# Probabilities added on POOL and maxima in spread waves: two attention stages of a decoder kernel

## The chip, the cores and the metric

The kernel runs on one core of one Trainium2 chip. The metric is device time in microseconds of one execution, as the median of several runs. All data are float32.

## The reference

A decoder of four layers works on x of 32 sequences x 56 tokens x 128 channels, with a context of 32 x 1500 x 96. Twelve steps follow one another (self attention, cross attention and feed forward of each layer). Two of them matter here, for which the reference is, cut:

```python
# layer 0, cross attention: 4 heads, only the 32 largest scores of each row count
scores = jnp.einsum('bthd,bghd->bhtg', Q, K) / np.sqrt(DH)
topv, topi = jax.lax.top_k(scores, 32)
probs = jax.nn.softmax(topv, axis=-1)
attn_mean = jnp.zeros_like(scores).at[bi, hi, ti, topi].set(probs).mean(axis=1)
c_t = jnp.einsum('btg,bgd->btd', attn_mean, V)
...
# layer 2, cross attention: 16 heads of 8 channels, softmax over the 1500 context positions
att = jax.nn.softmax(jnp.einsum('blhd,bmhd->blmh', q, k) * scale, axis=2)
out = jnp.einsum('blmh,bmhd->blhd', att, v).reshape(b, l, d)
```

## The kernel before

The kernel keeps x in SBUF with channels on the partitions and runs the twelve steps one after the other, each as a block with one program per engine, joined by semaphores. Each engine works through its own instructions in order, so the order of the calls in a body is the order of the work; a wait in front of an instruction holds back all that stands behind it on that engine. over_pairs calls a body for each of the 32 sequences (batches), two per turn of a hardware loop (thirteen turns back), the first and last two written out; par picks one of two buffers.

**cross_attention16** (layer 2, lines 973 to 1224). For a batch, keys (L1054) and values (L1061) are made from the context columns by TensorE (PE) in PSUM banks 0 to 2 and copied to SBUF by ScalarE (L1153, L1158). POOL writes the queries masked by head (L1041). The row maxima come first: tops (L1074) makes the scores of three of 24 groups per wave, in banks 0 to 2; VectorE reads each wave (read_tops, L1192) before the next may be written, eight waves per batch; negate (L1197) combines them, rows (L1082) and a ScalarE copy (L1163) turn them into rows. Then the scores are made again, transposed, in six units of two 125-key tiles: scores (L1095, L1098, the second adds the negative maximum) fills banks 3 to 6, ScalarE takes the exponential of the unit (exps, L1169) into one of two buffers probs_t, and sums multiplies it with the values (L1109) and with ones (L1112, the denominators) into bank 7. VectorE reads bank 7, keeps each head's own block and divides (finish, L1204 to L1213). PE's body interleaves batch b's scores and sums with keys, values and the tops of batch b + 1: sums of the batch before, rows, keys, scores 0, values, scores 1, sums 0, tops 0, and then four times scores u, a tops, sums u - 1, a tops. One instruction of the source gives two passes in the profile, so 8 matmuls of sums are 16 rows.

**top_k_attention** (layer 0, lines 2014 to 2326). Two tiles of 112 rows (2 heads x 56 tokens) per batch. PE makes the scores (L2123), ScalarE copies them (L2195); VectorE's search finds candidates (20 maxima of 75 columns, L2282) and then the 32 largest (L2270, L2272). ScalarE counts with a sign (L2212) how many scores lie above the 32nd; if a count is off, decide runs an exact search for that tile inside an If. The exponentials (L2221) are masked by VectorE for tile 0 (L2308) and by POOL for tile 1 (L2102, L2103). finish inverts the sum (L2313) and writes join_norm, the averaging matrix divided by each row's sum (L2317). PE's means (L2137, 48 short passes) averages the heads, context_means (L2146) multiplies with the context, queries (L2113) prepares two batches ahead, and keep_clock (L2153) issues three matmuls whose result nobody reads. PE's order in a body: scores of tile 0, means, scores of tile 1, context_means, queries, keep_clock.

## Time and profile before

| | |
|---|---|
| median of 3 runs | 4740.14 us (4729.95 to 4744.83) |
| the profiled execution | 4740.81 us, its span 4739.0 us |
| PE busy | 3967.9 us, 84% |
| VectorE (DVE) busy | 2442.8 us, 52% |
| ScalarE (ACT) busy | 1845.9 us, 39% |
| POOL (GpSimd) busy | 719.1 us, 15% |
| mean granted TensorE clock | 0.897 of 2.4 GHz |

The rows below come from one profiled execution. A timeline row has the start in us from the span's beginning, the duration in us, the engine, the line, the operation, the tile written and the tiles read, the shape, the count (xN, neighbouring instructions merged) and in brackets how long the engine was idle before it and what ended that. PEld is the load of weights into PE, which runs beside its matmuls. Matmuls overlap, so the distance from one start to the next says more than a duration does.

### The profile page before, as it was taken

The page shows a single profiled execution, that of the slowest core. Times are in us where ns is not written, and L with a number is a line of the kernel's source. Part 1 is how long each engine was busy: PE and PEld are TensorE (multiplying, and loading weights), DVE is VectorE, ACT ScalarE, POOL GpSimd, SP SyncE. Part 2 cuts the span into 40 slices and gives each one's busy share as a digit, 9 for nine tenths or more (in the row PEclk, how much of TensorE's full clock was granted, in tenths as well). Part 3 has the DMA queues.
Part 4 walks back from the last instruction along what each step waited for, and adds up shares of the span by engine and source line. Part 5 has one row for each costly group of instructions (what it writes and reads, how often), then busy time and mean ns, then how long its engine had stood idle before and what let it go on. Part 6 is the DMA issues. An engine that isn't in the chain of part 4 may idle for free. (4 is left out here: it accounts for less than half of the span.)

```text
span 4739.0 us, 84131 instructions
## 1 busy us (share of the span) xinstructions
PE 3967.9 (84%) x31843; PEld 2529.2 (53%) x31843; DVE 2442.8 (52%) x5102; ACT 1845.9 (39%) x2784; POOL 719.1 (15%) x669
## 2 busy tenths in 40 slices
PE   6998983279889997978988999999999677876898
PEld 2776762135457775535544555556555444543565
DVE  4778886722455553239953444444444444554443
ACT  4554651134434433452212333333333345554433
POOL 0444440000110000006630000000000111220100
PEclk7887876689989998989988999999999889888899
DMA  1221210001013331100000000000000000000254
GB/s 54 59 60 55 63 50 0 0 30 61 15 47 89 87 84 47 55 20 1 1 17 16 17 17 17 17 17 21 18 16 7 8 7 7 0 7 4 62 151 112
DMA packets 51709, 167.20 MB, mean 35 GB/s; under 512 B 18842, under 2 KB 20701, under 8 KB 51341
## 3 DMA queue, kind: packets, MB, share of 16 engines
q1 hardware_dynamic: 51469, 163.69, 12.1%
q8 instruction: 189, 3.10, 0.3%
q14 instruction: 51, 0.42, 0.0%
HBM read 162.41 MB, written 1.22 MB: 35 GB/s over the span
## 5 line engine op out<-in xcount | busy, mean ns | idle before, releaser
L1192 DVE TENSOR_REDUCE max_parts<-ps 112x3 f32<-112x1500 f32 x256 | 440.6, 1721 | 591.7 <-PE ps L1074 591.7
L1169 ACT ACTIVATE probs_t<-ps 125x1792 f32<-125x1792 f32 x192 | 319.5, 1664 | 507.7 <-PE ps L1098 507.7
L1074 PE MATMUL ps<-keys_t,q_masked 32*112 32x500 f32 x1536 | 289.0, 638 | 70.3 <-DVE max_parts L1192 68.8
L1095 PE MATMUL ps<-q_masked,keys_t 32*125 32x224 f32 x3072 | 325.2, 361 | 2.7 <-ACT probs_t L1169 1.8
L1098 PE MATMUL ps<-neg_max_rows,ones 1*125 1x224 f32 x3072 | 284.2, 353 | 0.0
L806 PE MATMUL ps<-ctx_t,q_ctx 97*112 97x500 f32 (+1 forms) x576 | 266.5, 600 | 4.7 <-ACT q_ctx L889 2.8
L1435 ACT ACTIVATE hidden<-ps,expert_w 128x448 f32<-128x448 f32 x272 | 172.5, 634 | 240.6 <-PE ps L1406 217.6
L959 DVE TENSOR_REDUCE max_parts<-ps 112x1 f32<-112x500 f32 (+1 forms) x288 | 194.4, 675 | 118.6 <-PE ps L806 112.4
L1109 PE MATMUL ps<-probs_t,values 125*32 125x224 f32 x3072 | 226.0, 367 | 32.5 <-issue 32.3
L1095 PEld LDWEIGHTS ps<-q_masked,keys_t 32*125 32x125 f32 x3072 | 202.1, 182 | 71.3 <-issue 53.6
L2137 PEld LDWEIGHTS ps<-join_norm,exps 112*125 112x125 f32 x1536 | 215.3, 229 | 41.8 <-issue 41.8
L2137 PE MATMUL ps<-join_norm,exps 112*125 112x56 f32 x1536 | 217.0, 313 | 21.0 <-POOL exps L2103 11.0
L1406 PE MATMUL ps<-x_norm,expert_w 128*128 128x448 f32 x544 | 220.4, 550 | 16.7 <-DMA expert_w<-in_L1f_e 8.6
L838 PE MATMUL ps<-ctx_r,probs_t 125*112 125x97 f32 (+1 forms) x2304 | 232.2, 257 | 0.0
L2102 POOL TENSOR_SCALAR scores<-scores,top 112x1500 f32<-112x1500 f32 x32 | 178.1, 5565 | 354.0 <-DVEq L2306 354.0
L1041 POOL TENSOR_TENSOR q_masked<-work,heads 128x896 f32<-128x896 f32 x32 | 54.1, 1690 | 1122.3 <-PE ps L1054 1122.1
L1112 PE MATMUL ps<-probs_t,ones 125*32 125x224 f32 x3072 | 222.3, 362 | 0.0
L838 PEld LDWEIGHTS ps<-ctx_r,probs_t 125*112 125x112 f32 (+1 forms) x2304 | 220.9, 162 | 2.4
L2123 PE MATMUL ps<-ctx_t,q_ctx 97*112 97x500 f32 x384 | 213.7, 704 | 9.3 <-DMA ctx_t<-mask_bias 9.3
L1421 PE MATMUL ps<-hidden,expert_w 128*128 128x448 f32 x544 | 215.2, 539 | 0.0
L902 ACT COPY probs_t<-ps 125x448 f32<-125x448 f32 (+1 forms) x192 | 84.2, 471 | 318.3 <-PE ps L819 315.6
L1452 DVE SCALAR_TENSOR_TENSOR gated<-ps,expert_w,gate_rows 128x448 f32<-128x448 f32 x64 | 43.8, 684 | 313.0 <-PE ps L1421 313.0
(419 smaller groups left out, 7563.1 us busy)
## 6 DMA issues: line engine op xcount, KB each, us to landing
ctx_t<-in_ctx_t SPq DMA_DIRECT2D x96, 562.5 KB, 5.0
ctx_r<-in_ctx_r SPq DMA_DIRECT2D x96, 509.2 KB
ctx_cols<-in_ctx_t SPq DMA_DIRECT2D x32, 562.5 KB, 4.2
gate_rows<-gates_l SPq DMA_DIRECT2D x16, 896.0 KB, 5.4
ctx_r<-in_ctx_r SPq DMA_DIRECT2D x96, 59.1 KB
expert_w<-in_L0f_e SPq DMA_DIRECT2D x9, 514.5 KB, 3.7
expert_w<-in_L1f_e SPq DMA_DIRECT2D x8, 514.5 KB, 3.6
enc_ff<-in_L2f_ff SPq DMA_DIRECT2D x4, 514.5 KB, 3.4
```

The costliest lines, as they stand in the source:

```text
L806: pe.matmul(k.bank(c, 0, K3, p1=RT), qp[:, par, t * RT:(t + 1) * RT], cx.t[:, par, c * K3:(c + 1) * K3], start=True, stop=True).then_inc(s ...
L838: mm = pe.matmul(k.bank(SUM_BANK, 0, DA, p1=RT), pt[:, pb, kt, :], cx.r[:, cpar, kt, :], start=(kt == 0), stop=(kt == KT - 1))
L1074: mm = pe.matmul(k.bank(MAX_BANK + i % 3, 0, K3, p1=R), qm[group(g), par, at:at + R], kt[group(g), par, c * K3:(c + 1) * K3], start=True, ...
L1095: pe.matmul(k.bank(S_BANK + g, 256 * j, 256 * j + GS, p1=KW), kt[group(g), par, n * KW:(n + 1) * KW], qm[group(g), par, g * GS:(g + 1) * G ...
L1098: mm = pe.matmul(k.bank(S_BANK + g, 256 * j, 256 * j + GS, p1=KW), ones[32 * g:32 * g + 1, :], nrow[32 * g:32 * g + 1, par, :], start=Fals ...
L1109: pe.matmul(k.bank(P_BANK, 0, GS, p0=32 * g, p1=32 * g + 32), v[:, par, n, group(g)], pt[:, u % 2, g, j, :], start=(n == 0), stop=False)
L1112: mm = pe.matmul(k.bank(P_BANK, SUM_AT, SUM_AT + GS, p0=32 * g, p1=32 * g + 32), ones[0:KW, 0:32], pt[:, u % 2, g, j, :], start=False, sto ...
L1169: act.activation(pt[:, u % 2], score_banks(), ACT.Exp).then_inc(exp_done, 1)
L1192: dve.tensor_reduce(parts[:, par, 3 * w:3 * w + 3], k.ps[0:R, MAX_BANK:MAX_BANK + 3, 0:K3], AX.X, ALU.max).then_inc(tops_read, 1)
L1406: pe.matmul(k.bank(f), w1(par, f), k.xn[:, ch(c)], start=True, stop=True).then_inc(up_ready, 1)
L1421: mm = pe.matmul(k.bank(4 + c % 2), w2(par, f), hid[:, c % 2, f, :], start=(f == 0), stop=(f == FC - 1))
L2137: mm = pe.matmul(k.bank(6 + n // KB, (n % KB) * S, (n % KB + 1) * S, p1=KW), ex[:, par, t, n * KW:(n + 1) * KW], joinn[:, par, t, :], star ...
```

## The change

In cross_attention16 the ones matmuls leave sums. Instead POOL adds the probabilities of the six units of a batch (five adds of 125 x 1792 into added_probs) and PE multiplies the sum with ones once per batch (total). probs_t has three buffers instead of two. The last division moves from VectorE to POOL; VectorE's read-out stands between the reads of wave 1 and wave 2. The keys get banks 4 to 6, are made two batches ahead at the end of a body, and values stand between waves 1 and 2. The tops waves stand all over the body, some between two halves of a scores unit. POOL's mask of the queries is made a batch ahead. In top_k_attention the product join_norm moves from VectorE to ScalarE (joins, ahead of the second count), means is cut in two halves, around two more keep_clock matmuls and two of the three score chunks of tile 1. The diff, cut to its core (eight leading blanks of each line left out):

```diff
-    MAX_BANK, S_BANK, P_BANK = 0, 3, 7
+    ADDS = UNITS - 1
+    V_WAVE = 2
+    MAX_BANK, S_BANK, KEY_BANK, P_BANK = 0, 3, 4, 7
...
+pt = k.sb(st, "probs_t", [KW, 3, 4, 2, GS])
+added = k.sb(st, "added_probs", [KW, 4, 2, GS])
...
+        def mask_queries(b, par):
             if since(b, 2):
-                pool.wait_ge(k_ready, b + 1)
+                pool.wait_ge(scores_ready, (b - 1) * UNITS)
+                pool.sem_inc(pool_turns, 1)
             pool.tensor_tensor(qm[:, par].rearrange("p (h t) -> p h t", h=HEADS),
                                bcast(qf[:, cols(b)].rearrange("p (a t) -> p a t", a=1), 1, HEADS),
                                bcast(k.heads[:, :].rearrange("p (h a) -> p h a", a=1), 2, S),
                                ALU.mult).then_inc(q_masked, 1)
+            pool.wait_ge(q_masked, b + 1)
+
+        def add(b, u):
+            pool.wait_ge(exp_done, b * UNITS + (u + 1))
+            if u == 1 and since(b, 1):
+                pool.wait_ge(totalled, b)
+            before = pt[:, 0] if u == 1 else added[:, :, :, :]
+            pool.tensor_tensor(added[:, :, :, :], before, pt[:, u % 3], ALU.add).then_inc(units_added, 1)
+            pool.wait_ge(units_added, b * ADDS + u)
+
+        def divide(b):
+            pool.wait_ge(inverse_ready, b + 1)
+            pool.sem_inc(pool_turns, 1)
+            pool.tensor_tensor(of[:, cols(b)], num[:, :], den[:, :], ALU.mult).then_inc(divided, 1)
+            pool.wait_ge(divided, b + 1)
+
+        def body(i, par, b):
+            if more(b):
+                mask_queries(b + 1, 1 - par)
+            if since(b, 1):
+                add(b - 1, UNITS - 1)
+            for u in range(1, UNITS - 1):
+                add(b, u)
+                if u == 1 and since(b, 1):
+                    divide(b - 1)
+        mask_queries(0, 0)
         over_pairs(pool, body)
+        add(NB - 1, UNITS - 1)
+        divide(NB - 1)
 
     @block.tensor
     def _(pe):
-        def keys(b, par, loaded):
-            pe.wait_ge(ctx_in[par], loaded)
-            if since(b, 1):
-                pe.wait_ge(tops_read, b * WAVES)
-            for c in range(3):
...
+            if 2 in chunks:
+                mm.then_inc(k_ready, 1)
 
         def values(b, par):
-            pe.wait_ge(k_moved, b + 1)
+            pe.wait_ge(tops_read, b * WAVES + V_WAVE)
             for n in range(KT):
                 mm = pe.matmul(k.bank(MAX_BANK + n // 4, (n % 4) * D, (n % 4 + 1) * D, p1=KW),
...
+                pe.wait_ge(k_moved, b + 1)
+                pe.wait_ge(q_masked, b + 1)
+                if since(b, 1):
+                    pe.wait_ge(tops_read, b * WAVES)
+            elif w == V_WAVE:
                 pe.wait_ge(v_moved, b + 1)
-                pe.wait_ge(q_masked, b + 1)
             else:
                 pe.wait_ge(tops_read, b * WAVES + w)
             for i in range(3 * w, 3 * w + 3):
                                    start=True, stop=True)
             mm.then_inc(rows_ready, 1)
 
-        def scores(b, par, u):
+        def scores(b, par, u, halves=(0, 1)):
             if u == 0:
                 pe.wait_ge(rows_moved, b + 1)
-            else:
+                if more(b):
+                    pe.wait_ge(k_moved, b + 2)
+            elif 0 in halves:
                 pe.wait_ge(exp_done, b * UNITS + u)
...
                                    nrow[32 * g:32 * g + 1, par, :], start=False, stop=True)
-            mm.then_inc(scores_ready, 1)
-
-        def sums(b, par, u):
-            pe.wait_ge(exp_done, b * UNITS + (u + 1))
-            if u == 0 and since(b, 1):
-                pe.wait_ge(out_read, b)
-            for j in range(2):
+            if 1 in halves:
+                mm.then_inc(scores_ready, 1)
+
+        def sums(b, par, u, halves=(0, 1)):
+            if 0 in halves:
+                pe.wait_ge(exp_done, b * UNITS + (u + 1))
+                if u == 0 and since(b, 1):
+                    pe.wait_ge(out_read, b)
+            for j in halves:
                 n = 2 * u + j
                 for g in range(4):
-                    pe.matmul(k.bank(P_BANK, 0, GS, p0=32 * g, p1=32 * g + 32), v[:, par, n, group(g)],
-                              pt[:, u % 2, g, j, :], start=(n == 0), stop=False)
+                    mm = pe.matmul(k.bank(P_BANK, 0, GS, p0=32 * g, p1=32 * g + 32), v[:, par, n, group(g)],
+                                   pt[:, u % 3, g, j, :], start=(n == 0), stop=(n == KT - 1))
+            if 1 in halves:
+                mm.then_inc(summed, 1)
+
+        def total(b, par):
+            pe.wait_ge(units_added, b * ADDS + ADDS)
+            for j in range(2):
                 for g in range(4):
                     mm = pe.matmul(k.bank(P_BANK, SUM_AT, SUM_AT + GS, p0=32 * g, p1=32 * g + 32), ones[0:KW, 0:32],
-                                   pt[:, u % 2, g, j, :], start=False, stop=(n == KT - 1))
-            mm.then_inc(summed, 1)
+                                   added[:, g, j, :], start=(j == 0), stop=(j == 1))
+            mm.then_inc(totalled, 1)
 
         def body(i, par, b):
-            loaded = i * 16 + 16 if par == 0 else i * 16 + 32
-            if since(b, 1):
-                sums(b - 1, 1 - par, UNITS - 1)
+            other = 1 - par
             rows(b, par)
             if more(b):
-                keys(b + 1, 1 - par, loaded)
+                tops(b + 1, other, 0)
             scores(b, par, 0)
             if more(b):
-                values(b + 1, 1 - par)
+                tops(b + 1, other, 1)
+            if since(b, 1):
+                total(b - 1, other)
             scores(b, par, 1)
+            if more(b):
+                values(b + 1, other)
             sums(b, par, 0)
+            scores(b, par, 2)
             if more(b):
-                tops(b + 1, 1 - par, 0)
-            for u in range(2, UNITS):
-                scores(b, par, u)
-                if more(b):
-                    tops(b + 1, 1 - par, 2 * u - 3)
-                sums(b, par, u - 1)
-                if more(b) and u < UNITS - 1:
-                    tops(b + 1, 1 - par, 2 * u - 2)
-        pe.wait_ge(filled, 3)
+                tops(b + 1, other, 2)
+            sums(b, par, 1)
+            scores(b, par, 3, (0,))
+            if more(b):
+                tops(b + 1, other, 3)
+            scores(b, par, 3, (1,))
+            sums(b, par, 2)
+            if more(b):
+                tops(b + 1, other, 4)
+            scores(b, par, 4)
+            if more(b):
+                tops(b + 1, other, 5)
+            sums(b, par, 3)
+            scores(b, par, 5, (0,))
+            if more(b):
+                tops(b + 1, other, 6)
+            scores(b, par, 5, (1,))
+            sums(b, par, 4)
+            if more(b):
+                tops(b + 1, other, 7)
+            if before(b, 2):
+                keys(b + 2, par, i * 16 + 32, range(3))
+            sums(b, par, 5)
...
-            if since(b, 1) or u >= 2:
-                act.wait_ge(summed, b * UNITS + (u - 1))
-            act.activation(pt[:, u % 2], score_banks(), ACT.Exp).then_inc(exp_done, 1)
+            if since(b, 1) or u >= 3:
+                act.wait_ge(summed, b * UNITS + (u - 2))
+                act.wait_ge(units_added, b * ADDS + (-2, -1, 0, 1, 1, 2)[u])
+            act.activation(pt[:, u % 3], score_banks(), ACT.Exp).then_inc(exp_done, 1)
 
         def body(i, par, b):
             move_rows(b, par)
-            if more(b):
-                move_keys(b + 1, 1 - par)
-            exps(b, 0)
-            if more(b):
-                move_values(b + 1, 1 - par)
-            for u in range(1, UNITS):
+            for u in range(UNITS):
                 exps(b, u)
+                if u == 1 and more(b):
+                    move_values(b + 1, 1 - par)
+            if before(b, 2):
+                move_keys(b + 2, par)
...
-        def finish(b):
-            dve.wait_ge(summed, b * UNITS + UNITS)
+        def read_out(b):
+            dve.wait_ge(totalled, b + 1)
...
+
+        def finish(b):
+            if since(b, 1):
+                dve.wait_ge(divided, b)
             own(dve.tensor_reduce(num[:, :], own_out[:, :, :].rearrange("p h t -> p t h"), AX.X, ALU.add))
             own(dve.tensor_reduce(den[:, :], own_sum[:, :, :].rearrange("p h t -> p t h"), AX.X, ALU.add))
-            own(dve.reciprocal(den[:, :], den[:, :]))
-            own(dve.tensor_tensor(of[:, cols(b)], num[:, :], den[:, :], ALU.mult))
+            dve.reciprocal(den[:, :], den[:, :]).then_inc(inverse_ready, 1)
 
         def body(i, par, b):
             own.restart()
-            if since(b, 1):
-                finish(b - 1)
+            for w in range(WAVES):
+                if w == 2 and since(b, 1):
+                    read_out(b - 1)
+                if w == V_WAVE and since(b, 1):
+                    finish(b - 1)
+                if more(b):
+                    read_tops(b + 1, 1 - par, w)
             if more(b):
-                for w in range(WAVES):
-                    read_tops(b + 1, 1 - par, w)
                 negate(b + 1, 1 - par)
...
-        def means(b, par, made):
-            for t in range(2):
-                pe.wait_ge(probs_ready[t], b + 1)
-            pe.wait_ge(join_ready, b + 1)
-
-            pe.wait_ge(qp_moved, made)
-            if since(b, 1):
-                pe.wait_ge(cm_moved, b)
-            for n in range(KT):
+            if 2 in chunks:
+                mm.then_inc(scores_ready, 1)
+
+        def means(b, par, made, tiles):
+            if 0 in tiles:
+                for t in range(2):
+                    pe.wait_ge(probs_ready[t], b + 1)
+                pe.wait_ge(join_ready, b * 2 + 2)
+
+                pe.wait_ge(qp_moved, made)
+                if since(b, 1):
+                    pe.wait_ge(cm_moved, b)
+            for n in tiles:
                 for t in range(2):
                     mm = pe.matmul(k.bank(6 + n // KB, (n % KB) * S, (n % KB + 1) * S, p1=KW),
                                    ex[:, par, t, n * KW:(n + 1) * KW], joinn[:, par, t, :], start=(t == 0),
                                    stop=(t == 1))
-            mm.then_inc(am_ready, 1)
+            if KT - 1 in tiles:
+                mm.then_inc(am_ready, 1)
...
             if ahead(b, 1):
                 scores(b + 1, 0, 1 - par, coming)
+            made = (b + 2) if ahead(b, 1) else NB
             if since(b, 2):
-                means(b - 2, par, (b + 2) if ahead(b, 1) else NB)
+                means(b - 2, par, made, range(KT // 2))
+                keep_clock(2)
             if ahead(b, 1):
-                scores(b + 1, 1, 1 - par, coming)
+                scores(b + 1, 1, 1 - par, coming, range(2))
+            if since(b, 2):
+                means(b - 2, par, made, range(KT // 2, KT))
+            if ahead(b, 1):
+                scores(b + 1, 1, 1 - par, coming, range(2, 3))
             if since(b, 2):
                 context_means(b - 2, par, i * 32)
             if ahead(b, 2):
                 queries(b + 2, par)
             if since(b, 2):
-                keep_clock(b - 2)
+                pe.wait_ge(cm_moved, b - 1)
+                keep_clock(3)
 
         pe.wait_ge(heads_split, 1)
         pe.wait_ge(ones_set, 1)
...
+            act.wait_ge(rc_ready, b + 1)
+            if since(b, 2):
+                act.wait_ge(am_ready, b - 1)
+            for t in range(2):
+                act.mul(joinn[:, par, t, :], join[:, :], rc[:, par, t:t + 1]).then_inc(join_ready, 1)
 
         def body(i, par, b):
             if since(b, 1):
                 move_qp(b + 2, par)
             if ahead(b, 1):
                 move_scores(b + 1, 0, 1 - par)
+            if since(b, 1):
+                joins(b - 1, 1 - par)
             count(b, 1, par)
+        act.wait_ge(join_in, 16)
         move_qp(0, 0)
         move_qp(1, 1)
         move_scores(0, 0, 0)
...
             own(dve.reciprocal(rc[:, par, :], totals[:, par, :, 0]))
-
-            if since(b, 2):
-                dve.wait_ge(am_ready, b - 1)
-            dve.tensor_tensor(joinn[:, par, :, :], bcast(join[:, :].rearrange("p (a t) -> p a t", a=1), 1, 2),
-                              bcast(rc[:, par, :].rearrange("p (a t) -> p a t", t=1), 2, S),
-                              ALU.mult).then_inc(join_ready, 1)
+            dve.sem_inc(rc_ready, 1)
 
         def body(i, par, b):
             own.restart()
```

## Rows read from the trace of the kernel before

**Rows 1.** Windows: busy us of PE, PEld, DVE, ACT, POOL; then clock, DMA, GB/s.
```profile
106.00:720.00 614.00, 558.40 (x2985) 408.19 (x2984) 488.52 (x2088) 336.17 (x558) 283.06 (x64) 0.81 0.21 56
2488.00:3710.00 1222.00, 1112.59 (x15268) 702.73 (x15266) 529.61 (x481) 418.91 (x286) 50.69 (x30) 0.97 0.06 16
```

**Rows 2.** Timeline, cross_attention16: start, length, engine, line, operation [idle before].
```profile
3006.82 0.57 PE L1082 MATMUL ps<-ident,neg_max 112*32 112x112 f32 x16
...
3007.32 2.78 PE L1054 MATMUL ps<-ctx_cols,wk_turned 97*128 97x500 f32 x6
...
3011.76 2.88 PE L1061 MATMUL ps<-xa_wv,ctx_cols 97*125 97x128 f32 x24
...
3014.58 0.66 PE L1095 MATMUL ps<-q_masked,keys_t 32*125 32x224 f32 x8
...
3014.68 1.44 ACT L1158 COPY values<-ps 125x1536 f32<-125x1536 f32 x1 [1.04 <-PE ps L1061]
...
3016.31 0.59 PE L1109 MATMUL ps<-probs_t,values 125*32 125x224 f32 x8
...
3017.96 0.68 PE L1074 MATMUL ps<-keys_t,q_masked 32*112 32x500 f32 x3
```

**Rows 3.** Timeline behind it: two waves of maxima.
```profile
3020.65 1.67 ACT L1169 ACTIVATE probs_t<-ps 125x1792 f32<-125x1792 f32 x1 [2.54 <-PE ps L1098]
...
3020.89 1.10 PE L1074 MATMUL ps<-keys_t,q_masked 32*112 32x500 f32 x6 [0.31 <-DVE max_parts L1192]
...
3021.92 0.59 PE L1109 MATMUL ps<-probs_t,values 125*32 125x224 f32 x8
...
3022.05 1.72 DVE L1192 TENSOR_REDUCE max_parts<-ps 112x3 f32<-112x1500 f32 x1 [1.21 <-PE ps L1074]
...
3023.82 0.68 PE L1074 MATMUL ps<-keys_t,q_masked 32*112 32x500 f32 x3 [0.18 <-DVE max_parts L1192]
```

**Rows 4.** Timeline: a turn of the PE loop, and two neg_max.
```profile
2968.06 0.98 PE L1109 MATMUL ps<-probs_t,values 125*32 125x224 f32 x8 [2.37 <-issue]
...
3005.65 0.18 DVE L1197 TENSOR_REDUCE neg_max<-max_parts 112x8 f32<-112x24 f32 x1
...
3041.40 0.18 DVE L1197 TENSOR_REDUCE neg_max<-max_parts 112x8 f32<-112x24 f32 x1
```

**Rows 5.** Source line 1197: ns min/median/max, first and last start.
```profile
L1197 DVE TENSOR_REDUCE neg_max<-max_parts x32: 179/181/182, 2517.2 to 3677.3; 112x8 f32<-112x24 f32 x32
```

**Rows 6.** Groups by line, POOL: busy us, mean ns, idle before.
```profile
L2103 POOL TENSOR_TENSOR exps<-exps,scores 112x1500 f32<-112x1500 f32 x32 | 107.6, 3362 | 2.7
...
L1850 POOL TENSOR_TENSOR q_products<-state,work 128x256 f32<-128x256 f32 x112 | 72.4, 646 | 12.1 <-PE ps L1884 10.3 <-DVE state L1941 1.8
...
L1041 POOL TENSOR_TENSOR q_masked<-work,heads 128x896 f32<-128x896 f32 x32 | 54.1, 1690 | 1122.3 <-PE ps L1054 1122.1
```

**Rows 7.** Timeline of delta_rnn, VectorE beside POOL.
```profile
2132.30 1.15 POOL L1842 TENSOR_TENSOR faded<-state,work 128x256 f32<-128x256 f32 x1 [12.29 <-DVE state L1941]
...
2132.86 0.68 DVE L1933 TENSOR_TENSOR updates<-ps,rnn_keys 128x512 f32<-128x512 f32 x1
```

**Rows 8.** Timeline of top_k_attention around two join_norm.
```profile
402.96 3.36 POOL L2103 TENSOR_TENSOR exps<-exps,scores 112x1500 f32<-112x1500 f32 x1
...
404.87 1.59 DVE L2317 TENSOR_TENSOR join_norm<-join,recip 112x112 f32<-112x112 f32 x1
...
422.39 1.68 DVE L2317 TENSOR_TENSOR join_norm<-join,recip 112x112 f32<-112x112 f32 x1
```

**Rows 9.** Timeline of top_k_attention: the first scores matmuls of two PE rounds.
```profile
140.10 2.68 PE L2123 MATMUL ps<-ctx_t,q_ctx 97*112 97x500 f32 x6
...
155.07 2.68 PE L2123 MATMUL ps<-ctx_t,q_ctx 97*112 97x500 f32 x6
```

**Rows 10.** Timeline of top_k_attention: a means that had to wait.
```profile
346.25 10.32 PE L2137 MATMUL ps<-join_norm,exps 112*125 112x56 f32 x48 [2.38 <-DVE join_norm L2317]
```

**Rows 11.** Source line 2313, recip.
```profile
L2313 DVE RECIPROCAL recip<-totals x32: 165/166/168, 118.7 to 719.3; 112x2 f32<-112x2 f32 x32
```

63 lines of the change are left out of this document (34 added, 29 removed).

## The prediction

> **What bounds the kernel now.** I read the busy time by stretches first [rows 1]. The two functions that the diff touches fill two stretches: top_k_attention, some 614 us, with the granted clock at 0.81 (so TensorE falls to its lower level of 1.2 GHz again and again), and cross_attention16, some 1220 us, at 0.97 and with PE busy for 91% of it. Nothing else changes, so the rest of the 4740.8 us of the profiled run stays (2 us of it lie outside the span of 4739.0; the median of the runs, 4740.1, is the same time, and I sum against 4740.8).
>
> In cross_attention16 the timeline gives a batch as a chain of PE steps, each worth the distance to the next start [rows 2]: rows 0.50, keys and scores 0 together 4.44, values 2.82, scores 1.73, sums 1.65. So keys alone are 2.71. From there the maxima pace it [rows 3]: a wave of tops starts at 3020.89, VectorE reads it from 3022.05 for 1.72, and the next wave starts at 3023.82. That is a round trip of 2.93 us, and PE idles 0.31 and 0.18 at its ends: four times two waves are 23.5 us in which PE has only 21 us of work, 4 x (2.62 + 1.03 + 1.65). A tops wave alone is 1.03, tops with scores behind it 2.62 (3017.96 to just before the exponentials at 3020.65), since they overlap a little. The step from one neg_max to the next is 35.75 us, 3005.65 to 3041.40 [rows 4]; over all 31 steps it is (3677.3 - 2517.2)/31 = 37.42 [rows 5], as 13 turns of the PE loop cost 2.6 to 4.4 us each (2.37 us of idle that the profile calls issue, at times with slow matmuls behind it) and the first step 5.5.
>
> In top_k_attention the quickest steps are 17.5 us, join_norm to join_norm [rows 8], and VectorE fills them: two searches, the mask, join_norm. When PE runs through at 2.4 GHz its own round is shorter, 140.10 to 155.07, 14.97 us [rows 9]. It then catches up, waits (2.38 us for join_norm), and falls to 1.2 GHz: one means then takes 10.3 us [rows 10], two thirds of a full round, and VectorE then waits for PE. By the starts of recip the mean step is (719.3 - 118.7)/31 = 19.37 [rows 11]: 58 us above 31 times 17.5, of which some 33 belong to two batches that run the exact search and 25 to these falls.
>
> **cross_attention16, step by step.** Removed: the ones matmuls of L1112, two of four groups in each sums. A sums falls from 1.65 to half and its fill, 0.88: six are 4.6 us less per batch. Added: total, two groups, 0.88. PE gains 3.7 us, if it can use them. Moved: values from between scores to between waves 1 and 2, keys to the batch's end, three waves to its front; so the round trip of 2.93 runs beside all of the batch. I walk a steady batch, at 2.4 GHz, from the start of rows at 0:
> rows to 0.50; tops 0 and scores 0 to 3.12; tops 1 must wait for the read of wave 0, 0.50 + 2.93 = 3.43, to 4.46; total to 5.34; scores 1 (exponential 0 ran 3.2 to 4.9) to 7.07; values to 9.89; sums 0 to 10.77; scores 2 to 12.50; tops 2 (values copied from 9.99 for 1.44 [rows 2], 11.5, no wait) to 13.53; sums 1 to 14.41; half of scores 3 to 15.28; tops 3 at 15.43; other half to 17.28; sums 2 to 18.16; tops 4 at 18.36 and scores 4 to 20.98; tops 5 at 21.29 to 22.32; sums 3, half of scores 5 to 24.07; tops 6 at 24.22, other half to 26.07; sums 4 to 26.95; tops 7 at 27.15 to 28.18; keys (exponential 5 ended at 27.8) to 30.89; sums 5 to 31.65.
> The step is 31.65 instead of 35.75, 4.10 less. What is late next is again the round trip: waves 2 to 7 are 2.93 apart, with PE idle for 0.15 to 0.31 at each, 1.3 in all. neg_max is ready at 30.3, before rows; ScalarE copies the keys (some 1.4 us, as the values) until 0.75 and the rows until 1.15 of the next batch, before scores 0 at 1.5. Its exponentials wait for no buffer.
>
> **The new work on POOL.** Five adds of 125x1792 per batch are not in the trace. The nearest rows are POOL's two-stream products: 3362 ns for 1500 elements and 646 ns for 256 [rows 6], a line that gives 4.0 us at 1792. The form with a repeated operand, 1690 for 896, gives 3.4 as lower end; POOL's compare, 5.5 us for 1500, gives 6.6 as upper end. I take 4.0, the same form. A batch is 5 x 4.0 + 1.7 for the mask + 0.3 for the divide = 22 of 31.65 us. The tight place is the end: exponential 3 is done at 19.06, and add 3, add 4, the mask and add 5 queue behind it on POOL to 19.06 + 12 + 1.7 = 32.8, where total wants it at 31.65 + 4.46 = 36.1 and the mask, done at 28.8, is wanted by tops 0 at 32.15. So adds cost nothing up to (36.1 - 19.06 - 1.7)/3 = 5.1 us each. Behind a late add would stand total, so all of PE. Division goes to POOL too; VectorE reads out and inverts between waves 1 and 2, where the walk leaves it free from 6.3 to 13.7.
> Do the adds and VectorE disturb each other? A VectorE product of PSUM and SBUF ran 0.68 us in the midst of a POOL product of 1.15 [rows 7], as it does alone; read-out has that form, the maxima read PSUM only. I cost this at nothing; the price if wrong is up to one add, 4 us, for each of two read-outs, of which 7 us are covered.
> The Trainium skill, SBUF — State Buffer, "Who interferes with whom", states that a DVE instruction with two SBUF inputs and a GpSimd instruction that reads SBUF exclude each other, the later one waiting in full. By that rule the new VectorE code of this stage has no such instruction and the cost stays nothing; read as any two-input instruction it would cost 1 us a batch, 31 us.
>
> 31 steps x 4.10 = 127 us. The loop turns stay as they are (a PE loop of the same kind). The last batch has no maxima and a unit there takes about 3.5 us, so POOL's adds at 4.0 become the bound, and add 5, total and the POOL divide stand alone at the end: 5 us back. Net 122.
>
> **top_k_attention.** join_norm leaves VectorE. It takes 1.59 and 1.68 us for 112x112; the first, 404.87, ends 0.14 us after POOL's product of 402.96 (3.36) [rows 8], so it mostly waits for POOL. VectorE's step becomes 17.5 - 1.7 = 15.9. ScalarE gets two products of 112x56: between nothing and the 1.44 of its values copy each, and with 56 columns beside 1536 I take 0.2; they stand ahead of the sign of the second tile, which it delays by some 0.6; that sign is wanted half a step later. PE gets two keep_clock matmuls in the midst of means: three of scores with 500 columns each take 2.68 [rows 9], so two of 388 take 1.4. PE's round is 14.97 + 1.4 = 16.35 at 2.4 GHz, now longer than VectorE's. PE should therefore rarely wait, and rarely fall. Gain in an ordinary step 17.5 - 16.35 = 1.15, over 29 steps 33 us; of the 25 us of falls I count half, 12. Net 45; ends 0 and 70.
> The Trainium skill, TensorE: Matmul & The Clock Gate, states that activity releases the throttle and idling brings it back; the fall behind 2.38 us of waiting agrees [rows 10]. By the page a PE that never waits never falls, and the stage would gain 33 + 25 = 58 us, 13 more than I sum.
>
> **Sum.** 4740.8 - 122 - 45 = 4574, say 4575.
>
> **Rivals.**
> **A,** top-k gains nothing (0.18): PE, now the longest chain at 16.3 and 1.4 us longer, still falls to 1.2 GHz in the light means matmuls, where every lost microsecond now shows: 4740.8 - 122 = 4619, to 4650 if the walk is 1 us off too. For it: PE at 1.2 GHz takes over 20 us a round. Against it: the new matmuls stand just where it falls.
> **B,** POOL becomes the bound (0.10): an add at the compare's rate, 6.6 us, gives 33 + 2 = 35.2 a batch, so 0.5 x 31 = 17 less 5, and with 45: about 4684. Against it: 3362 ns is nearly constant over 32 runs.
> **C,** slower (0.05): POOL's adds run at half rate through contention, as the POOL product beside a two-SBUF VectorE product takes 1.15 instead of 0.65 [rows 6, 7]. 8 us each are 42 us a batch: 31 x 6.3 + 5 - 45 = 155 more, 4896. It decides from 5a + 2 = 35.75 + 40/31, an add of 7.0 us. Against it: nothing on VectorE here reads SBUF twice.
> **D,** the change does less than it says (0.05): a wait that I didn't see, as of total in front of scores 1, eats the PE time, the round trip stays as the bound and both stages stay as they are, within 10 us of 4740.
>
> **How the numbers follow.** The forecast case, both stages gaining, has 0.62: its own range is 4525 (step of 31.0, top-k 70) to 4640 (step of 33, top-k 15). The range of 8 in 10 goes to 4655, so as to take in A; B, C and D are left out. A measurement of this kernel tells about 0.3%, 14 us, from no change. Faster by more: 0.62 + 0.18 + 0.10 and a part of D, 0.91; within: 0.04; slower: 0.05.
>
> **What would show it.** In the changed profile: the mean of POOL's added_probs row at 4.0 us; neg_max starts 31.65 apart, with tops waves 2 to 7 at 2.93; sums with half the passes; no PE wait for added_probs; recip starts about 16.4 apart, a granted clock near 1.0 in that stretch, and no VectorE wait for scores above 1 us. I am wrong if the adds take over 5.1 us, if PE idles ahead of total, if the loop turns cost much more than 3.5 us each, or if means still shows passes at half clock in most batches.

## The result and the profile after

| | before | changed |
|---|---|---|
| median | 4735.05 us (4725.24 to 4744.83, 4 runs) | 4520.24 us (4518.71 to 4523.56, 4 runs) |
| profiled execution, span | 4740.81, 4739.0 us | 4518.71, 4516.9 us |
| PE, VectorE busy | 3967.9, 2442.8 us | 3809.9, 2384.6 us |
| ScalarE, POOL busy | 1845.9, 719.1 us | 1859.9, 1362.4 us |
| mean granted clock | 0.897 | 0.914 |

The ratio is 0.955, with a 95% interval of 0.953 to 0.957: 215 us faster by the medians, 222.1 by the two spans. The forecast was 4575, with a range of 4525 to 4655.

The windows of the two stages in the changed kernel (busy us of PE, PEld, DVE, ACT, POOL; clock, DMA share, GB/s), beside [rows 1]:

```profile
106.00:672.00 566.00, 525.82 (x3109) 374.68 (x3108) 439.84 (x2059) 353.84 (x623) 281.17 (x63) 0.94 0.22 61
2440.00:3490.00 1050.00, 994.51 (x12686) 605.57 (x12684) 514.01 (x441) 417.55 (x287) 695.17 (x221) 0.97 0.06 17
```

top_k_attention now has a clock of 0.94 where it had 0.81, and cross_attention16 has PE busy for 95% of its time where it was 91%. The source lines of recip and neg_max, against [rows 11] and [rows 5], put the time in its places:

```profile
L2406 DVE RECIPROCAL recip<-totals x32: 166/166/168, 119.5 to 670.8; 112x2 f32<-112x2 f32 x32
...
L1262 DVE TENSOR_REDUCE neg_max<-max_parts x32: 180/180/181, 2466.2 to 3456.7; 112x8 f32<-112x24 f32 x32
```

recip: 551.3 us from first to last, 600.6 before, 49.3 saved. neg_max: 990.5 us, 1160.1 before, 169.6 saved. What lies between and around them is 3.2 us shorter. Together 222.1.

A part of the 3.2 us hides two larger ones. From the last neg_max to the first matmul behind cross_attention16 (L222, the projection of its output) it is 30.3 us before and 40.1 now, so the last batch is 9.8 us longer. And from there to the end, where the change touches nothing, it is 1031.4 us before and 1020.1 now, 11.3 shorter. The windows of the last batch, before and after:

```profile
3677.30:3707.60 30.30, 24.07 (x432) 15.89 (x421) 5.32 (x13) 10.33 (x7) 0.00 (x0) 0.94 0.01 2
```

```profile
3456.70:3496.80 40.10, 32.57 (x337) 19.83 (x337) 4.87 (x11) 10.33 (x7) 22.33 (x8) 0.57 0.01 1
```

Two exponentials of it and the wait for the last addition, in the changed kernel:

```profile
3476.05 1.66 ACT L1234 ACTIVATE probs_t<-ps 125x1792 f32<-125x1792 f32 x1 [3.48 <-PE ps L1133]
...
3481.20 1.67 ACT L1234 ACTIVATE probs_t<-ps 125x1792 f32<-125x1792 f32 x1 [3.48 <-PE ps L1133]
...
3492.17 0.98 PE L1155 MATMUL ps<-added_probs,ones 125*32 125x224 f32 x16 [2.43 <-POOL added_probs L1051]
```

A unit takes 5.15 us there in place of 3.58, at a granted clock of 0.57 in place of 0.94.

The timeline of a steady batch in cross_attention16:

```profile
3008.29 2.78 PE L1082 MATMUL ps<-ctx_cols,wk_turned 97*128 97x500 f32 x6
...
3009.57 3.99 POOL L1051 TENSOR_TENSOR added_probs<-added_probs,probs_t 125x1792 f32<-125x1792 f32 x1 [0.16 <-POOL q_masked L1040]
...
3010.17 0.18 DVE L1262 TENSOR_REDUCE neg_max<-max_parts 112x8 f32<-112x24 f32 x1
...
3011.11 1.41 ACT L1217 COPY keys_t<-ps 128x1500 f32<-128x1500 f32 x1 [3.10 <-PE ps L1082]
...
3012.66 0.68 PE L1107 MATMUL ps<-keys_t,q_masked 32*112 32x500 f32 x3 [0.30 <-ACT keys_t L1217]
...
3016.61 0.96 PE L1155 MATMUL ps<-added_probs,ones 125*32 125x224 f32 x16
...
3042.07 0.18 DVE L1262 TENSOR_REDUCE neg_max<-max_parts 112x8 f32<-112x24 f32 x1
```

Two things are to be seen. The step is 31.90 us, 3010.17 to 3042.07 [rows 4 had 35.75], 0.25 more than the forecast of 31.65. The first wave of tops waits 0.30 us for ScalarE's copy of the keys, done at 3012.5, which the forecast had left out. And the last addition ends at 3013.56, 3.0 us before PE asks for it at 3016.61, so POOL is hidden. The groups of POOL, busy us and mean ns:

```profile
L1051 POOL TENSOR_TENSOR added_probs<-added_probs,probs_t 125x1792 f32<-125x1792 f32 x128 | 509.7, 3982 | 56.7 <-ACT probs_t L1234 47.2 <-POOL q_masked L1040 4.7 <-POOL added_probs L1051 4.4
L1051 POOL TENSOR_TENSOR added_probs<-probs_t 125x1792 f32<-125x1792 f32 x32 | 127.5, 3985 | 292.8 <-ACT probs_t L1234 292.8
```

An addition takes 3.98 us, as forecast.

What the forecast didn't have: **all** steps are 31.90, those over a turn of PE's loop too (one step, the first, is 33.70). Before, 13 turns cost 46.2 us (their steps were 38.3 to 40.1 us long) and the first step 5.5. Below, "a turn" is a step of neg_max that holds a jump back of PE's loop. Another row of the two pages changes with it, the DMA queue that brings PE's instructions (packets, MB, share of 16 engines). That it is PE's is shown by thin_shift26 below, which changes PE's code alone and takes it from 184 packets to 68. Before:

```profile
q8 instruction: 189, 3.10, 0.3%
```

After:

```profile
q8 instruction: 68, 1.11, 0.1%
```

In the DMA view of 2700 to 3300 us, the middle of cross_attention16, the kernel before has this row:

```profile
q8 instruction: 72, 1.18, 0.8%
```

That is a packet every 8 us. The same view of the changed kernel has no such row. The loop of the changed kernel is no longer fetched again in each turn. The experiments are mostly about why.

### The profile page after: what moved, and what is told of

Its sections match the earlier page's. It is cut to its first block and busy times, and to the rows that moved or that the text cites. A ratio compares the mean times of both kernels' runs of the same rounds, so it can differ in the third digit from the quotient of the medians.

```text
span 4516.9 us, 80079 instructions
## 1 busy us (share of the span) xinstructions
PE 3809.9 (84%) x29403; PEld 2392.3 (53%) x29403; DVE 2384.6 (53%) x5038; ACT 1859.9 (41%) x2848; POOL 1362.4 (30%) x860
## 3 DMA queue, kind: packets, MB, share of 16 engines
q8 instruction: 68, 1.11, 0.1%
## 5 line engine op out<-in xcount | busy, mean ns | idle before, releaser
L1051 POOL TENSOR_TENSOR added_probs<-added_probs,probs_t 125x1792 f32<-125x1792 f32 x128 | 509.7, 3982 | 56.7 <-ACT probs_t L1234 47.2
L1130 PE MATMUL ps<-q_masked,keys_t 32*125 32x224 f32 x3072 | 302.0, 375 | 3.0 <-ACT neg_max_rows L1227 0.5
L1133 PE MATMUL ps<-neg_max_rows,ones 1*125 1x224 f32 x3072 | 265.4, 356 | 0.0
L1914 POOL TENSOR_TENSOR faded<-state,work 128x256 f32<-128x256 f32 x112 | 125.5, 1121 | 446.6 <-issue 353.1
L1130 PEld LDWEIGHTS ps<-q_masked,keys_t 32*125 32x125 f32 x3072 | 174.3, 185 | 97.3 <-issue 49.6
L1051 POOL TENSOR_TENSOR added_probs<-probs_t 125x1792 f32<-125x1792 f32 x32 | 127.5, 3985 | 292.8 <-ACT probs_t L1234 292.8
L2212 PEld LDWEIGHTS ps<-join_norm,exps 112*125 112x125 f32 x1536 | 188.2, 200 | 41.7 <-issue 40.9
L2375 DVE MAX8 candidates<-scores 112x8 f32<-112x75 f32 x1280 | 182.7, 223 | 26.7 <-issue 17.1
```

The source lines that it names most:

```text
L1051: pool.tensor_tensor(added[:, :, :, :], before, pt[:, u % 3], ALU.add).then_inc(units_added, 1)
L1130: pe.matmul(k.bank(S_BANK + g, 256 * j, 256 * j + GS, p1=KW), kt[group(g), par, n * KW:(n + 1) * KW], qm[group(g), par, g * GS:(g + 1) * G ...
L1133: mm = pe.matmul(k.bank(S_BANK + g, 256 * j, 256 * j + GS, p1=KW), ones[32 * g:32 * g + 1, :], nrow[32 * g:32 * g + 1, par, :], start=Fals ...
L2212: mm = pe.matmul(k.bank(6 + n // KB, (n % KB) * S, (n % KB + 1) * S, p1=KW), ex[:, par, t, n * KW:(n + 1) * KW], joinn[:, par, t, :], star ...
```

## The experiments

**First four: which part of the change frees the turns?** One matmul of the source is four instructions of PE (in the changed kernel, 256 ones matmuls of total give 512 rows of PEld and 512 of PE). A turn of the loop, two batches, has 478 matmuls before and 398 in the changed kernel. Theory S is the size alone; the rivals are the order of the work around the turn (theory P of the first three expectations), and top-k.

thin_before: the kernel before, with the ones matmuls for the first key tile alone, so that its denominators leave out eleven of the twelve tiles.

```diff
-                        for g in range(4):
+                        for g in range(4 if n == 0 else 0):
                             mm = pe.matmul(k.bank(P_BANK, SUM_AT, SUM_AT + GS, p0=32 * g, p1=32 * g + 32), ones[0:KW, 0:32],
```

> The kernel before with the ones matmuls of cross_attention16 left out except those of the first key tile (so its denominators are incomplete); nothing else is changed. Theory S (size): the cost of a turn of the PE loop, 2.6 to 4.4 us in the kernel before and nothing in the changed one, hangs on the number of matmuls in the loop, 478 per turn before (239 per batch), 398 changed, 302 here; so the 13 turns cost nothing here, and all long steps of neg_max are alike. Theory P (place): it hangs on what stands around the turn, and a sums right behind it stays exposed, so the turns still cost some 46 us. Both: the round trip of 2.93 us per wave still holds the middle of a batch, so of the 4.2 us of matmuls only those of sums 0 and sums 5 are won, 1.5 us: steps of 34.2 instead of 35.75. S: 4735 - 46 - 31 x 1.5 = 4642. P: 4688.

It took 4765.64 us (4748.67 to 4819.33, 10 runs), ratio 1.0066, interval 1.0029 to 1.0103. (The expectation miscounts: a turn has 390 matmuls.) Inside a turn the step was 34.46 us, 1.29 less than before, as expected. But the turns took 41.7 to 47.9 us, 7 to 13 each, and ate all of it. So fewer matmuls than in the changed kernel, and yet its turns aren't free. Size alone isn't the answer. Its source line of neg_max and the instruction queue of its page:

```profile
L1197 DVE TENSOR_REDUCE neg_max<-max_parts x32: 179/181/182, 2516.8 to 3721.2; 112x8 f32<-112x24 f32 x32
```

```profile
q8 instruction: 184, 3.01, 0.3%
```

spread_only: the changed kernel with the ones matmuls back in each sums and without additions and total.

```diff
+                        for g in range(4):
+                            mm = pe.matmul(k.bank(P_BANK, SUM_AT, SUM_AT + GS, p0=32 * g, p1=32 * g + 32), ones[0:KW, 0:32],
+                                           pt[:, u % 3, g, j, :], start=False, stop=(n == KT - 1))
...
-                    if since(b, 1):
-                        total(b - 1, other)
```

> The changed kernel with the ones matmuls back in every sums; POOL's adds and total are gone, all of the new order stays. Matmuls per turn of the PE loop are 478 again. The walk of a batch gets 6 x 0.77 - 0.88 = 3.7 us more PE work, of which the idle time at the waves (0.15 to 0.31 each) takes up 1.3: steps of 34.3, between 33.9 and 35.6. Theory S: the turns cost 2.6 to 4.4 us again, 46 in all: 4520 + 31 x 2.4 + 46 = 4640. Theory P: no turn cost, as sums and rows stand around the turn as in the changed kernel: 4594.

4753.63 us (4735.7 to 4763.65), ratio 1.0016, 0.9996 to 1.0035: no change to before. The steady step was 34.73 us, but all 13 turns took 42.5 to 46.0, and three steps between them 38.0 to 39.6. With thin_before this gives a square of steady steps: 35.75 before, 34.46 with fewer matmuls in the old order, 34.73 with the new order alone, 31.90 with both. Either part alone brings some 1 to 1.3 us, both 3.85: in the old order the round trip of the maxima [rows 3] keeps most of what fewer matmuls free (PE is busy 29.2 us of a steady step in place of 33.8, and idle 5.2 in place of 2.0), and in the new order the ones matmuls fill what the spread frees (busy 33.7 of 34.7).

pad40: the changed kernel with 40 matmuls of one element at the end of each batch, so 478 a turn again.

```diff
                     sums(b, par, 5)
+                    for _ in range(40):
+                        pe.matmul(k.bank(P_BANK, 511, 512, p1=1), ones[0:1, 0:1], ones[0:1, 0:1], start=True, stop=True)
```

> The changed kernel with 40 matmuls of one element at the end of each batch in cross_attention16, so that a turn of the PE loop has 478 matmuls, as in the kernel before; order, waits and all other work stay. They lengthen each step of neg_max by some 3 to 6 us, alike for all. Theory S: besides this every second step (those with a turn) is 2.6 to 4.4 us longer than its neighbour. Theory P: the steps are all alike.

4750.29 us (4741.88 to 4778.84, 5 runs), ratio 1.0019. Steady step 33.73, turns 38.9 to 46.9, with 202 packets. The added matmuls themselves account for 31 x 1.83 = 57 us of the 230. Of the rest, 130 us lie in the 13 turns by its trace and 42 in five steps between them, of 38 to 49 us; what lengthened those five no run shows.

topk_old: the changed kernel with top_k_attention as before.

> The changed kernel with top_k_attention as before; only cross_attention16 is changed against the kernel before. If the two parts add up, 4735 less 170 = 4565, so that top_k_attention is worth 49 us of the 219; its starts of recip again run 17.5 at the quickest and 19.4 on average.

4583.01 us (4566.82 to 4595.49), ratio 0.9643, 0.9614 to 0.9673. Steps of 31.90 at every turn; recip ran from 117.4 to 719.5, 50.8 us longer than in the changed kernel. In its profiled execution, the slowest of its four, the first step of cross_attention16 took 48.0 instead of 33.7 us, at a granted clock of 0.61 instead of 0.96; what took the clock down there stays open. The turns don't hang on top-k.

**Then: is it the place of the loop?** Counted in blocks of 256 instructions (the size is the Trainium skill's, cited below; a packet of the queue carries 16.4 KB), the body of the loop is 7.6 blocks long before and 6.4 in the changed kernel; how many blocks it touches depends on where it begins. Theory P from here on: the turns are free if all the touched blocks stay loaded. thin_before's body (6.25) begins elsewhere than that of the changed kernel, since there is other code ahead of it. Put nothing but a few matmuls of one element ahead of the first batch, and leave the body alone:

```diff
+                for _ in range(26):
+                    pe.matmul(k.bank(P_BANK, 511, 512, p1=1), ones[0:1, 0:1], ones[0:1, 0:1], start=True, stop=True)
                 over_pairs(pe, body)
```

thin_shift26 is thin_before with 26 of them:

> The kernel before, with the ones matmuls for the first key tile of a batch alone (leaves the other key tiles out of the probability sums, as thin_before did), and with 26 matmuls of one element on PE just ahead of the first batch of cross_attention16. The loop body and all the code inside it is that of thin_before; it only begins 104 instructions (0.41 of a fetched block of 256) later. Theory P (place): a loop turn costs nothing when the blocks that the loop touches all stay loaded, and how many it touches depends on where it begins in a block; thin_before's loop, 6.25 blocks long, touches one block too many, and this shift mends it. Then all 31 steps of neg_max stand 34.5 us apart, the turns with them, their total is about 1068 (thin_before: 1204), the instruction queue of PE carries some 70 packets in place of 184, and the time is about 4630 us. Theory Q (what the loop does, not where it stands: for instance the missing waits or the order of before): the turns keep their 42 to 48 us, and the time is 4765 us as that of thin_before.

4645.65 us (4636.88 to 4668.63), ratio 0.9785, 0.9749 to 0.9822. The steps are 34.46 to 34.55 throughout, but for the first. The source line of neg_max, and from the page the instruction queue:

```profile
L1199 DVE TENSOR_REDUCE neg_max<-max_parts x32: 179/180/181, 2524.1 to 3595.6; 112x8 f32<-112x24 f32 x32
```

```profile
q8 instruction: 68, 1.11, 0.1%
```

1071.5 us, 133 less than thin_before (1204.4), for 26 matmuls that do nothing. after_shift38 is the other way round, the changed kernel with 38 of them:

> The changed kernel with 38 matmuls of one element on PE just ahead of the first batch of cross_attention16, so that its loop begins 152 instructions (0.59 of a block) later; the loop is the same, 6.39 blocks long. Theory P (place): the loop now touches one block more than stays loaded, and its 13 turns cost 7 to 13 us again: steps of 31.9 us inside and 39 to 45 at the turns, a total of 1080 to 1160 in place of 990.5, more than 100 packets on PE's instruction queue in place of 68, and 4610 to 4690 us. Theory Q (the size or the order of the loop decides alone): steps of 31.9 us throughout and 4520 us, 2 us more at most for the added matmuls.

4692.48 us (4683.68 to 4697.58), ratio 0.9886, 0.9851 to 0.9921: 172 us slower than the changed kernel. The same two rows:

```profile
L1264 DVE TENSOR_REDUCE neg_max<-max_parts x32: 180/180/182, 2464.4 to 3630.1; 112x8 f32<-112x24 f32 x32
```

```profile
q8 instruction: 185, 3.03, 0.3%
```

Steps of 31.90 inside, turns of 41.0 to 46.4, one 52.8; 1165.7 us in all. Its timeline shows what a turn costs (idle time before the instruction in brackets):

```profile
2678.44 0.58 PE L1115 MATMUL ps<-ident,neg_max 112*32 112x112 f32 x12 [3.06 <-issue]
2681.62 0.59 PE L1115 MATMUL ps<-ident,neg_max 112*32 112x112 f32 x4 [2.61 <-issue]
...
2693.68 5.48 PE L1090 MATMUL ps<-xa_wv,ctx_cols 97*125 97x128 f32 x24
```

The two neg_max around that turn:

```profile
2673.59 0.18 DVE L1264 TENSOR_REDUCE neg_max<-max_parts 112x8 f32<-112x24 f32 x1
...
2719.30 0.18 DVE L1264 TENSOR_REDUCE neg_max<-max_parts 112x8 f32<-112x24 f32 x1
```

And its windows behind that point:

```profile
2682.00:2700.00 18.00, 18.00 (x136) 13.27 (x132) 5.75 (x7) 4.47 (x4) 3.99 (x2) 0.51 0.01 2
2700.00:2755.00 55.00, 50.94 (x656) 29.79 (x648) 26.73 (x21) 21.80 (x15) 39.80 (x13) 1.00 0.08 23
```

PE idles 5.7 us at issue, in two pieces; nothing that the profile shows holds it. Then the granted clock is 0.51 for 18 us, the level of 1.2 GHz, and the values take 5.48 us where they take 2.89 in the changed kernel. This turn is (2719.30 - 2673.59) - 31.90 = 13.8 us long: 5.7 of idle and 8 of half clock. So the idle is the smaller part. The clock goes with what the other kernels paid as well: the kernel before, with a shorter idle (2.37 us [rows 4]), paid only 3.6 us a turn, and its clock mostly held, 0.99 over 2700 to 3300 us, where spread_only had 0.89. The windows of the two:

```profile
2700.00:3300.00 600.00, 551.76 (x7640) 351.20 (x7637) 264.19 (x240) 210.88 (x144) 27.04 (x16) 0.99 0.06 17
```

```profile
2700.00:3300.00 600.00, 568.05 (x7205) 376.07 (x7198) 244.65 (x211) 198.64 (x136) 29.87 (x30) 0.89 0.06 16
```

The Trainium skill, Runtime: NRT & Kernel Launch, Instruction fetch mechanics, says that an engine's instruction memory is a FIFO filled in blocks of 256 instructions (16 KiB), 2048 instructions for PE, and that a taken branch to a target outside of the current window of two blocks forces a fetch before execution goes on. The packets here are of that size (1.11 MB in 68), and the idle at the turn with packets on the queue agrees. The window of two blocks does not: the changed kernel jumps back over 6.39 blocks without a packet in 600 us, and the measurement decides.

after_shift64 moves the loop by 64 matmuls, exactly 256 instructions. If only the place in a block counts, it must be free again:

> The changed kernel with 64 matmuls of one element on PE just ahead of the first batch of cross_attention16: its loop begins 256 instructions, exactly one fetched block, later, so at the same place in a block as in the changed kernel. Theory P (place in the block): steps of 31.9 us at every turn again, a total of 991 us, 69 packets on PE's instruction queue and 4520 to 4525 us. Theory Q (any work put ahead of the loop, or its distance, is what brought the turns back in after_shift38): turns of 41 to 46 us and about 4690 us.

4539.78 us (4527.07 to 4545.44), ratio 0.9569, 0.9537 to 0.9600. 31.90 at every turn, 69 packets. The median is some 20 us above that of the changed kernel. In its profiled execution (4545.44) 6 us more lie ahead of the first neg_max, 7 in the first step (40.9 in place of 33.7) and 13 behind the last, and none in the turns. I expected no more than 5. The first step had a granted clock of 0.84 in place of 0.96, and nearly all of the 13 lie behind cross_attention16, in 1032.9 us that were 1020.1 in the changed kernel and 1031.4 before. Code ahead of and behind the loop has moved by whole blocks, so the place in a block doesn't explain it; what does stays open. With no cost in the turns, the distance, or work ahead of the loop, is ruled out as the cause.

pad20 asks whether anything under 2048 instructions stays loaded. It is pad40 with 20 in place of 40, a body of 1796 instructions:

> The changed kernel with 20 matmuls of one element at the end of each batch of cross_attention16, 438 in a loop turn, whose body is then 1796 instructions (7.02 blocks) long in place of 1636 (6.39). Theory P: a body of over 7 blocks touches 8 wherever it begins, so it never stays loaded: steps of 32.8 us inside (pad40 had 33.7 for twice as many), 41 to 46 us at the 13 turns, some 185 packets and 4690 to 4730 us. Theory S (anything below 2048 instructions stays loaded): steps of 32.8 us throughout, a total of 1019, 70 packets, 4548 us.

4721.96 us (4705.45 to 4757.19, 8 runs), ratio 0.9968. Steady step 32.74, turns 42.7 to 53.7, 187 packets. It does not stay.

In a table; "start" is my count of PE's compiled instructions up to the body, in blocks of 256, without the whole blocks. The true start is off by a constant that the trace doesn't give.

| kernel | body, blocks | start | packets | cost of a turn |
|---|---|---|---|---|
| changed, adds_twice | 6.39 | .45 | 68 | 0 (adds_twice 0.2 us) |
| kc1 | 6.39 | .39 | 68 | 0 |
| topk_old, order_old, kc0 | 6.39 | .32 | 68 | 0 |
| after_shift64 | 6.39 | .45 | 69 | 0 |
| thin_shift26 | 6.25 | .54 | 68 | 0 |
| thin_before | 6.25 | .14 | 184 | 7 to 13 us |
| after_shift38 | 6.39 | .04 | 185 | 9 to 21 us |
| pad20 | 7.02 | .07 | 187 | 10 to 21 us |
| pad40 | 7.64 | .70 | 202 | 5 to 13 us |
| spread_only | 7.63 | .82 | 202 | 8 to 11 us |
| before | 7.62 | .39 | 189 | 2.6 to 4.4 us |

With any constant from 0.68 to 0.86 added, all the bodies that touch seven blocks are free and all that touch more are not. That rule fits every kernel, but it is inferred from these rows; what was shown directly is that the place decides.

The packets of a single turn bear the rule out, with the same constant. With it before, thin_before, after_shift38 and pad20 touch eight blocks, and pad40 and spread_only nine. The first four bring exactly 9 packets in each turn, the other two exactly 10, and the free kernels none once the loop is loaded. The DMA view of one turn, before (3005.65 to 3079.82 us) and spread_only (2974.54 to 3055.23):

```profile
q8 instruction: 9, 0.15, 0.8%
```

```profile
q8 instruction: 10, 0.16, 0.8%
```

By this count all the blocks that a body touches, and one more, are fetched again in a turn, also where the body is only 6.25 blocks long.

**What POOL's slack is worth.** adds_twice has two of the five additions done twice:

```diff
+                    if u in (2, 3):
+                        pool.tensor_tensor(spare[:, :, :, :], before, pt[:, u % 3], ALU.add)
                     pool.tensor_tensor(added[:, :, :, :], before, pt[:, u % 3], ALU.add).then_inc(units_added, 1)
```

> The changed kernel, where POOL does the additions of unit 2 and of unit 3 twice (the first time into a buffer that nobody reads), 6 additions... in all 7 of 4.0 us a batch in place of 5. By the changed kernel's timeline one more addition would be nearly hidden (the last one would end at 3017.0, and PE's total asks for it at 3016.6); with both, the last one ends at 3020.8 and the mask of the queries at 3016.7, where PE's first search for the maxima asks for it at 3012.7: 4.1 to 4.2 us late in each batch. Theory R (the additions cost nothing up to that slack and one for one beyond): steps of 36.0 us, 31 x 4.1 = 127 us more, 4650 us. Rival: POOL's additions also slow VectorE or the exponentials down where they run beside them, so that the loss is above 180 us; or PE is the bound in other places too and hides half of it, 4585 us.

4919.29 us (4915.48 and 4923.1), ratio 1.0368, 1.0324 to 1.0413: 399 us more, where theory R gave 127. The timeline has the lateness about where it was expected, but the steps are 44.3 to 44.5 us. PE in the timeline, and the window behind it:

```profile
3001.69 1.18 PE L1110 MATMUL ps<-keys_t,q_masked 32*112 32x500 f32 x3 [4.97 <-POOL q_masked L1041]
```

```profile
3000.00:3010.00 10.00, 8.31 (x64) 4.83 (x64) 3.33 (x2) 1.66 (x1) 5.37 (x2) 0.50 0.00 0
3010.00:3020.00 10.00, 10.00 (x77) 8.37 (x78) 2.42 (x6) 2.92 (x2) 4.26 (x2) 0.53 0.02 4
3020.00:3030.00 10.00, 9.68 (x146) 6.26 (x146) 4.99 (x3) 3.52 (x4) 6.51 (x2) 1.00 0.19 54
```

PE waits 4.97 us for the mask of the queries, which stands behind the additions on POOL, and then runs at 0.50 until about 3018. A step is 12.5 us longer: 5 of waiting and 7.5 of half clock. The place of the wait was read rightly, its length at 4.1 us, and its price at a third. The loss is above the 180 us by which the expectation would know its rival, and yet the rival falls: the additions were 3.96 to 3.99 us here as well, VectorE's maxima 1.72 and the exponentials 1.66, as in the kernel before.

**What works in top_k_attention.** order_old keeps the joins on ScalarE, but gives PE the order of before:

```diff
-                        means(b - 2, par, made, range(KT // 2))
-                        keep_clock(2)
+                        means(b - 2, par, made, range(KT))
...
-                        scores(b + 1, 1, 1 - par, coming, range(2))
-                    if since(b, 2):
-                        means(b - 2, par, made, range(KT // 2, KT))
-                    if ahead(b, 1):
-                        scores(b + 1, 1, 1 - par, coming, range(2, 3))
+                        scores(b + 1, 1, 1 - par, coming)
```

> The changed kernel, where PE in top_k_attention has the order of before again (the second scores behind all of the means, no keep_clock between them), while the joins stay where the change put them. In topk_old all of the function was as before, and recip went from 551 to 600 us with 14 us more at the start of cross_attention16. Theory T (the new order of PE is what brings the gain, since the scores fill the wait for the probabilities): recip takes 590 to 600 us here as well, and the time is 4560 to 4583 us. Rival (the joins, one less wait for VectorE ahead of the means, bring it): 550 to 565 us and 4520 to 4535 us.

4564.31 us (4548.64 to 4574.45), ratio 0.9632, 0.9592 to 0.9671. recip took 589.0 us (118.0 to 707.0). So the joins alone bring 13.1 us (602.1 to 589.0) and the order of PE 37.7 (589.0 to 551.3). kc0 keeps the new order, without its two keep_clock matmuls; kc1 has one of them:

```diff
-                        keep_clock(2)
```

> The changed kernel without the two matmuls of keep_clock between the halves of the means (kc1 had one of them and took 4523 us, as the changed kernel). If they do nothing for the clock in this place: 4520 us, recip 551 us. If PE's clock needs them: the rows of PE in a round stand at twice their duration in part, recip goes towards 600 us and the time above 4550 us.

> The changed kernel with one matmul of keep_clock in top_k_attention in place of two, each about 0.5 us of PE before the second half of the means. Where PE's clock has no need of them and PE ends each step, 31 x 0.2 to 0.5 us are saved: 4505 to 4515 us. Rival: the engine waits for VectorE there, so nothing changes: 4520 us. It also begins the loop of cross_attention16 16 instructions (0.06 of a block) earlier; by theory P that is too little to change its turns, which stay at 31.9 us.

kc0: 4576.85 us (4559.35 and 4594.34), ratio 0.9656; recip 590.5 us, all of the order's gain gone. kc1: 4522.97 us (4520.12 to 4544.06), ratio 0.9546, 0.9506 to 0.9585; recip 554.7 us. One of the two does the work, and to leave out the other gains nothing. The timeline of kc0 shows a fall, and the windows around it the clock:

```profile
345.16 3.19 PE L2196 MATMUL ps<-ctx_t,q_ctx 97*112 97x500 f32 x4 [0.56 <-ACT scores L2276]
...
348.15 5.12 PE L2212 MATMUL ps<-join_norm,exps 112*125 112x56 f32 x24
```

```profile
330.00:345.00 15.00, 14.53 (x97) 10.55 (x95) 11.65 (x62) 10.95 (x20) 8.89 (x2) 1.00 0.28 78
345.00:363.00 18.00, 17.84 (x68) 13.56 (x69) 10.26 (x50) 7.61 (x17) 8.97 (x2) 0.53 0.22 65
```

0.56 us of waiting, with the light passes of means around it, stands ahead of 18 us at 0.53. In the changed kernel the clock is 1.00 over 300 to 400 us.

No run came out below the changed kernel. In the steady batch of cross_attention16 little is left, as PE is idle for 1.3 us of 31.9. No run tried the last batch, where the lower clock costs some 6 us (25.7 us from the first exponential to the last, 19.3 before).

## Why the prediction was right or wrong

By its sum 167 us were to be saved in the profiled execution; 222.1 were. Term by term, forecast and measured:

| term | forecast | measured |
|---|---|---|
| steady step of cross_attention16, 31 x | 4.10, so 127 | 3.85, so 119.4 |
| loop turns and first step | 0 | 50.2 |
| last batch, up to L222 | -5 | -9.8 |
| top_k_attention | 45 | 49.3 |
| the steps behind cross_attention16, which the change doesn't touch | 0 | 11.3 |
| the rest | 0 | 1.7 |

Without the turns the sum would have been 5 us off, 167 and 171.9, and that is luck in part: the walk was 7.6 us too high and the last batch 4.8 too cheap, top-k 4.3 too low, and the last two rows, 13 us, lie outside the work that the forecast was about.

**The step that failed** is "The loop turns stay as they are (a PE loop of the same kind)". They cost 46.2 us before and nothing after (the first step went from 5.5 to 1.8 us over the steady one). The rows had shown the cost as idle time at issue [rows 4], with no engine and no transfer behind it, and I took it for a property of the loop. It belongs to the loop's length and place: with 80 fewer matmuls a turn and a favourable start, PE's loop isn't fetched again. Nor was the direction given: after_shift38 has the same work and turns of 13 us, 172 us slower. The range, which ended 5 us above the measured 4520, had no term for this on either side, though the instruction queue stands on the page of before with 189 packets, 72 of them in a stretch that only repeats one loop.

**The walk** missed by 0.25 us a step, 8 us: tops 0 waits 0.30 us for the copy of the keys. The walk had that copy run until 0.75 us of the batch and still let tops 0 start at 0.50; it only looked whether scores 0 could start. It also has a slip: sums 5 is given 0.76 us where the five others have 0.88, and with 0.88 the step would have been 31.77. Its other steps hold, and its reason with them: the square of thin_before, spread_only and both parts shows that neither part brings the 3.85 us alone.

**The last batch** was forecast 5 us longer and is 9.8. The bound that was forecast, POOL's additions at 4.0 us a unit, isn't it: a unit takes 5.15 us, and the additions wait for the exponentials by 1.2 us of it. PE's clock is at 0.57 there (0.94 before), and from the first exponential to the last the batch is 6.4 us longer. That it fell because the ones matmuls are gone from between PE's waits is likely, but no run tests it. The last addition, total and the divide behind them bring the other 3.5.

**POOL.** 3.98 us for an addition, 4.0 forecast, from two points of the same form [rows 6]. Rivals B and C fall with it, also for adds_twice, where POOL is at its busiest. Whether an addition and VectorE's read-out disturb each other the runs don't test, since the two never meet: in a steady batch of the changed kernel the read-out is over when the first addition starts.

```profile
3018.38 0.38 DVE L1269 TENSOR_TENSOR own_out<-ps,quad 128x224 f32<-128x224 f32 x1
3018.80 0.39 DVE L1271 TENSOR_TENSOR own_sum<-ps,quad 128x224 f32<-128x224 f32 x1
...
3021.27 3.99 POOL L1051 TENSOR_TENSOR added_probs<-probs_t 125x1792 f32<-125x1792 f32 x1 [7.71 <-ACT probs_t L1234]
```

None of the 32 products of own_out and of own_sum overlaps an addition, neither here nor in adds_twice. What did run beside the additions is VectorE's maxima, which read PSUM alone, and the exponentials, 1.72 and 1.66 us as before. The evidence on the products is that of the kernel before. In delta_rnn [rows 7] the VectorE product of PSUM and SBUF ran its 0.68 us beside POOL's; what stretched POOL's product to 1.15 us, where one alone took 0.64, was a product of two SBUF tiles that had begun just before it:

```profile
2132.26 0.69 DVE L1928 TENSOR_TENSOR products<-state,rnn_keys 128x512 f32<-128x512 f32 x1
```

By the rule cited of the Trainium skill, SBUF — State Buffer, Who interferes with whom, a VectorE instruction with two SBUF inputs and a POOL instruction that reads SBUF contend, and one with a single SBUF input outside the two-port modes doesn't; the rows of delta_rnn agree with both. But what I gave for a late addition, its lateness alone, was too little. C's break-even of 7.0 us an addition would lie lower, since PE's wait takes the clock with it.

**top_k_attention** was 4 us off (45 and 49.3), for the reason given and with two misses that cancel. Three starts of recip in the changed kernel show its ordinary steps, 16.4 and 17.0 us in turn:

```profile
240.10 0.17 DVE L2406 RECIPROCAL recip<-totals 112x2 f32<-112x2 f32 x1
...
256.53 0.17 DVE L2406 RECIPROCAL recip<-totals 112x2 f32<-112x2 f32 x1
...
273.54 0.17 DVE L2406 RECIPROCAL recip<-totals 112x2 f32<-112x2 f32 x1
```

Before they were 17.6 to 17.7. That is 26 us over some 27 steps, where 33 were forecast from 16.35 for each. The long steps, those with a fall of the clock, were eight before, of 19.3 to 22.7 us and 22 us over the ordinary in all; one of 19.6 is left. That is 19 us, where 12 were forecast. The other 4 lie in the steps with an exact search and at the ends. In order_old and kc0 the ordinary steps are 16.4 and 17.0 us too, but long ones of 18.3 to 23.3 stand between them again, eleven and seven: the shorter step comes with the joins, about half of its gain is lost again to the falls, and 37.7 us hang on matmuls which keep PE from a pause in its light passes. Rival A, top-k gaining nothing, was nearly what kc0 does: 10 us of its gain are left. The Trainium skill, TensorE: Matmul & The Clock Gate, What's actually happening, says that PE's clock is throttled by default and that activity releases it; the 1.00 of the changed kernel over 200 to 400 us agrees. The prediction's estimate from it, for a PE that never waits, was 58 us; 49.3 were measured, with a clock of 0.94 in the stage: 1.00 over 200 to 400 and 500 to 600 us, and lower in the stretches that hold the start (0.90 to 200 us) and the two exact searches (0.91 over 400 to 500, 0.75 from 600 us).

**Rival D,** that the change does less than it says, fell: sums, total and additions are all in the trace as described.

## What to carry to other kernels

Idle time at issue at the turn of a loop is no constant: look whether the instruction queue has packets while a loop repeats, and if so make the body shorter or move its start, here by a few dozen matmuls ahead of it, before judging an edit by its time. An edit's measured gain can be mostly this: the same edit is worth 215 us here (4735 to 4520) or, with 38 idle matmuls ahead of the loop, 48 (4741 to 4692). And a wait put before a PE that is otherwise full costs what follows at half clock as well, here about one and a half times the wait again, so that slack on an engine beside it is worth more than its microseconds.

## What the runs showed of the hardware

- PE fetches its instructions anew in each turn, or never, by the start of the body: 26 matmuls of one element ahead of an unchanged loop took the stage from 1204.4 to 1071.5 us, 38 ahead of another brought it from 990.5 to 1165.7, and 64 left the turns at nothing. A body of 1796 instructions did not stay loaded. A turn that fetches brings 9 packets of 16.4 KB, or 10 where the body touches one block more by the rule above, and the free ones none.
- An idle of 0.56 us in light work stood ahead of 18 us at 0.53 of the clock in kc0; in the kernel before, 2.37 us at a turn amid heavy work mostly left it up (0.99 over 2700 to 3300 us). With 5.7 us in two pieces it fell.
- A POOL addition of 125x1792 in float32 takes 3.98 us, 3.97 to 3.99 in all the 160, with VectorE's reads of PSUM and ScalarE's exponentials beside it. In delta_rnn a POOL product of 0.64 us took 1.15 when a VectorE product of two SBUF tiles had begun just before it.
